# Feed-forward stage: sums and residual moved off VectorE, and a step's work put in another order

## The edit

What moves between engines: the layer-norm sums and sums of squares are made by ScalarE with accumulating activations (`add_rows`, `add_squares`) in place of VectorE's batch-norm instructions. The softmax sum, its reciprocal and the weights are made by GpSimd (`soft_weights`). The residual row is added in PSUM by a product with the identity at the head of `project`, and ScalarE copies the result out (`copy_out`).

What changes in form: a weigh unit is one VectorE operation over both halves (128x1024) in place of two. A score product is split into two of 256 columns each. What changes in order: a step of TensorE begins at weights unit 2, with units 0 and 1 of the next step at its end; scores, inner products and the projection, cut into quarters (the first quarter in the same step, and the second in two pieces), stand between the units. Indices of step n+1 are turned ahead of unit 7 of step n. VectorE, ScalarE and GpSimd follow with orders of their own, and layer norm runs three steps ahead.

```diff
-        AA = [[bank(f"f_AA{s}{c}") for c in range(2)] for s in range(2)]
+        AA = [ctx.enter_context(nc.psum_tensor(f"f_AA{s}", [128, 2, 512], F32)) for s in range(2)]
...
                 c, f = k // 2, k % 2
-                nc.tensor.matmul(WK[:], zT[:, par, c * TP:c * TP + TP], wc[:, 512 * f:512 * f + 512], start=True, stop=False)
-                nc.tensor.matmul(WK[:], ones[:], bias[:, 512 * f:512 * f + 512], start=False, stop=True).then_inc(s_ready.sem, 1)
+                for q in range(2):
+                    nc.tensor.matmul(WK[:, 256 * q:256 * q + 256], zT[:, par, c * TP:c * TP + TP],
+                                     wc[:, 512 * f + 256 * q:512 * f + 256 * q + 256], start=True, stop=False)
+                    mm = nc.tensor.matmul(WK[:, 256 * q:256 * q + 256], ones[:],
+                                          bias[:, 512 * f + 256 * q:512 * f + 256 * q + 256], start=False, stop=True)
+                mm.then_inc(s_ready.sem, 1)
 
...
 
-            def project(n, par, c):
-                if c == 0:
+            def project(n, par, c, some):
+                if c == 0 and some[0] == 0:
                     upto(pe, aa_taken[0], n, aa_taken[0].per)
-                    upto(pe, half_weighed, n, 1)
+                    upto(pe, aa_taken[1], n, aa_taken[1].per)
                     upto(pe, added, n, 0)
-                else:
-                    upto(pe, aa_taken[1], n, aa_taken[1].per)
-                for k in range(NP):
+                    pe.wait_ge(hr_loaded[par], 16 * (n // 2 + 1))
+                if some[0] == 0:
+                    nc.tensor.matmul(OT[:, c * DIM:c * DIM + DIM], ident[:], hr[:, par, c, :], start=True, stop=False)
+                for k in some:
                     mm = nc.tensor.matmul(OT[:, c * DIM:c * DIM + DIM], act_in[:, par, k, c * TP:c * TP + TP], wu[:, k, :],
-                                          start=(k == 0), stop=(k == NP - 1))
-                if c == 1:
+                                          start=False, stop=(k == NP - 1))
+                if c == 1 and some[-1] == NP // 2 - 1:
+                    mm.then_inc(drained.sem, 1)
+                if c == 1 and some[-1] == NP - 1:
                     mm.then_inc(out_ready.sem, 1)
 
...
             for n, pair, par, has1, has2, behind in steps(pe):
+                weights(n, 2)
+                if has2:
+                    scores(n + 2, par, 0)
                 if behind:
-                    project(n - 1, 1 - par, 0)
-                turn_cols(n, n + 1 if has1 else n)
+                    project(n - 1, 1 - par, 0, range(16, 24))
+                if has2:
+                    scores(n + 2, par, 1)
                 if behind:
-                    inner(n, par, range(INNER[-2], INNER[-1]))
-                    project(n - 1, 1 - par, 1)
-                for u in range(UNITS):
-                    weights(n, u)
-                    if has2:
-                        if u == 1:
-                            turn_z(n + 2)
-                        elif 2 <= u < 6:
-                            scores(n + 2, par, u - 2)
-                    if has1 and u >= 2:
-                        inner(n + 1, 1 - par, range(INNER[u - 2], INNER[u - 1]))
-            project(NS - 1, (NS - 1) % 2, 0)
-            project(NS - 1, (NS - 1) % 2, 1)
+                    project(n - 1, 1 - par, 0, range(24, 32))
+                weights(n, 3)
+                if has2:
+                    scores(n + 2, par, 2)
+                weights(n, 4)
+                if has2:
+                    scores(n + 2, par, 3)
+                if behind:
+                    project(n - 1, 1 - par, 1, range(0, 16))
+                weights(n, 5)
+                if has1:
+                    inner(n + 1, 1 - par, range(0, 4))
+                weights(n, 6)
+                if behind:
+                    project(n - 1, 1 - par, 1, range(16, 32))
+                if has1:
+                    turn_cols(n + 1, n + 2 if has2 else n + 1)
+                weights(n, 7)
+                if has1:
+                    inner(n + 1, 1 - par, range(4, 10))
+                    weights(n + 1, 0)
+                    inner(n + 1, 1 - par, range(10, 13))
+                project(n, par, 0, range(0, 16))
+                if has1:
+                    weights(n + 1, 1)
+                    inner(n + 1, 1 - par, range(13, 16))
+                if n + 3 < NS:
+                    turn_z(n + 3)
+            project(NS - 1, (NS - 1) % 2, 0, range(16, 32))
+            project(NS - 1, (NS - 1) % 2, 1, range(0, 16))
+            project(NS - 1, (NS - 1) % 2, 1, range(16, 32))
 
         @block.scalar
...
 
+            def add_rows(fr, par):
+                if fr:
+                    upto(act, nmean_done, fr - 1, 1)
+                for c in range(2):
+                    last = nc.scalar.activation(junk[:, c], hx[:, par, c, :], ACT.Identity, accum_out=sums[:, c:c + 1])
+                last.then_inc(sums_done.sem, 1)
+
+            def add_squares(fr, par):
+                upto(act, nmean_done, fr, 1)
+                if fr:
+                    upto(act, veps_done, fr - 1, 1)
+                act.sem_inc(spare, 1)
+                for c in range(2):
+                    last = nc.scalar.activation(junk[:, 2 + c], hx[:, par, c, :], ACT.Square, bias=nmean[:, c:c + 1],
+                                                accum_out=squares[:, c:c + 1])
+                last.then_inc(squares_done.sem, 1)
+
+            def copy_out(n, par):
+                upto(act, out_ready, n, 1)
+                nc.scalar.copy(hr[:, par].rearrange("p c d -> p (c d)"), OT[:, 0:2 * DIM]).then_inc(added.sem, 1)
+
...
                 for k in some:
+                    if fr >= 2 and k == 0:
+                        upto(act, drained, fr - 2, 1)
+                    if fr >= 2 and k == NP // 4:
+                        upto(act, out_ready, fr - 2, 1)
                     upto(act, inner_ready, fr, k + 1)
...
             for n, pair, par, has1, has2, behind in steps(act):
-                copy_cols(n, par)
+                if has1:
+                    key_numbers(n + 1)
+                for k in range(4):
+                    if has2:
+                        copy_scores(n + 2, par, k)
+                if has1:
+                    exps(n + 1)
+                if n + 3 < NS:
+                    act.wait_ge(hx_loaded[1 - par], 16 * ((n + 3) // 2 + 1))
+                    add_rows(n + 3, 1 - par)
+                if has1:
+                    relu(n + 1, 1 - par, range(0, 4))
                 if behind:
-                    relu(n, par, range(INNER[-2], INNER[-1]))
-                if has2:
-                    act.wait_ge(hx_loaded[par], pair * 16 + 32)
-                    normalise(n + 2, par)
-                    copy_z(n + 2, par)
-                if has1 and behind:
-                    upto(act, out_ready, n - 1, 1)
-                    act.sem_inc(spare, 1)
-                for u in range(2, UNITS):
-                    if has2 and 2 <= u < 6:
-                        copy_scores(n + 2, par, u - 2)
-                    if has1:
-                        if u == 2:
-                            key_numbers(n + 1)
-                        if u == UNITS - 1:
-                            exps(n + 1)
-                        relu(n + 1, 1 - par, range(INNER[u - 2], INNER[u - 1]))
+                    copy_out(n - 1, 1 - par)
+                if n + 3 < NS:
+                    add_squares(n + 3, 1 - par)
+                if has1:
+                    copy_cols(n + 1, 1 - par)
+                    relu(n + 1, 1 - par, range(4, 10))
+                if n + 3 < NS:
+                    normalise(n + 3, 1 - par)
+                if has1:
+                    relu(n + 1, 1 - par, range(10, 16))
+                if n + 3 < NS:
+                    copy_z(n + 3, 1 - par)
+            copy_out(NS - 1, (NS - 1) % 2)
...
             def add_up(fr):
                 met(fr)
                 mark(V.tensor_tensor(half[:, 0:4], pick[:, 0:4], pick[:, 4:8], ALU.add))
-                upto(dve, exp_done, fr, 1)
-                V.tensor_reduce(esum[:, 0, :], ex[:, 1], axis=AX.X, op=ALU.add).then_inc(dve_step.sem, 1)
-                n_step[0] += 1
-                upto(dve, dve_step, fr, n_step[0] - 1)
+                met(fr)
                 mark(V.tensor_tensor(half[:, 4:6], half[:, 0:2], half[:, 2:4], ALU.add))
-                upto(dve, dve_step, fr, n_step[0] - 1)
-                V.reciprocal(esum[:, 1, :], esum[:, 0, :]).then_inc(dve_step.sem, 1)
-                n_step[0] += 1
-                upto(dve, dve_step, fr, n_step[0] - 1)
+                met(fr)
                 mark(V.tensor_tensor(got[:].rearrange("p d r -> p (d r)"), half[:, 4], half[:, 5], ALU.add))
 
             def places(fr):
 
-                upto(dve, dve_step, fr, n_step[0] - 1)
-                V.tensor_tensor(wcol[:].rearrange("p (c k h) -> p c h k", c=2, k=TK),
```

(208 more changed lines are left out.)

47 lines of the change are left out of this document (28 added, 19 removed).

## The program it belongs to

```python
x = layernorm(h)
q = (x @ Wq + bq).reshape(-1, 8, 128)
q1, q2 = q[..., :64], q[..., 64:]
s1 = einsum('bhc,hnc->bhn', q1, keys[:, 0])        # 64 scores per head and side
s2 = einsum('bhc,hnc->bhn', q2, keys[:, 1])
s1t, i1 = top_k(s1, 8)
s2t, i2 = top_k(s2, 8)
all_scores = (s1t[..., :, None] + s2t[..., None, :]).reshape(-1, 8, 64)
all_idx = (i1[..., :, None] * 64 + i2[..., None, :]).reshape(-1, 8, 64)
scores, best = top_k(all_scores, 8)
indices = take_along_axis(all_idx, best, axis=-1)  # 8 of 4096 rows per head
inner = einsum('bd,bhkd->bhk', x, w_down[indices])
vals = relu(inner) * softmax(scores, axis=-1)
out = h + einsum('bhk,bhkd->bd', vals, w_up[indices])
```

## The kernel as it stood

| what | value |
|---|---|
| median time of 3 runs | 7587.62 us (7584.79 to 7591.33) |
| the profiled execution: its own time, its span | 7579.68 us, 7577.9 us |
| mean granted TensorE clock | 0.92 |
| busy over the span: PE, PEld, DVE, ACT, POOL | 6384.9, 4881.8, 6667.7, 3260.5, 1882.3 us |
| start of the first and the last copy of turned indices (one a step) | 4920.9 us, 7526.4 us |
| one weights unit on TensorE (96 products of L1405) | 1.36 to 1.37 us |
| one copy on ScalarE: scores, indices, weights' parts (means) | 585, 372, 495 ns |
| one residual addition on VectorE (mean) | 413 ns |
| stage in front of the feed-forward stage ends | about 4875 us |

### Its profile

How to read it: one execution, slowest core, us unless ns; L and a number is a source line. 1 busy time by engine, 2 the same in 40 slices (tenths; PEclk the granted TensorE clock), 3 DMA queues, 4 the chain that set the end, 5 groups by cost and what they waited for, 6 DMA issues and landing times. The chain is left out here.

```text
span 7577.9 us, 210914 instructions
## 1 busy us (share of the span) xinstructions
PE 6384.9 (84%) x81726; PEld 4881.8 (64%) x81726; DVE 6667.7 (88%) x24235; ACT 3260.5 (43%) x6997; POOL 1882.3 (25%) x2655
## 2 busy tenths in 40 slices
PE   9799999999999997277777777689898898989888
PEld 9566666666666665155555555467777777777777
DVE  1788888888888886799999999699999999999998
ACT  0466666666666664155555555322222222222222
POOL 0223232222322222344444444201010110101010
PEclk9899999999999999588888888789999999999998
DMA  7222222222222221000000000100000000000000
GB/s 213 57 65 55 61 64 56 64 58 62 58 59 61 54 66 29 2 5 4 5 4 5 4 5 4 36 9 9 11 9 11 11 9 11 9 11 9 11 11 7
DMA packets 335660, 245.52 MB, mean 32 GB/s; under 512 B 36150, under 2 KB 333401, under 8 KB 334332
## 3 DMA queue, kind: packets, MB, share of 16 engines
q1 hardware_dynamic: 334716, 232.82, 11.3%
HBM read 61.50 MB, written 13.04 MB: 10 GB/s over the span
## 5 line engine op out<-in xcount | busy, mean ns | idle before, releaser
L580 DVE TENSOR_REDUCE negmax<-S 99x4 f32<-99x788 f32 x1024 | 995.7, 972 | 188.1 <-PE S L344 184.4
L467 ACT ACTIVATE probs<-ST 99x792 f32<-99x792 f32 x1024 | 850.5, 831 | 585.2 <-PE ST L354 571.2
L1393 PE MATMUL f_IN<-f_zT,f_wd 128*128 128x256 f32 x3200 | 821.1, 404 | 0.0
L1405 PE MATMUL f_AA<-f_hotp,f_hot 64*128 64x32 bf16 x38400 | 549.9, 175 | 281.2 <-DVE f_act L1667 235.3
L1405 PEld LDWEIGHTS f_AA<-f_hotp,f_hot 64*128 64x128 bf16 x38400 | 513.1, 94 | 381.3 <-issue 364.3
L1418 PEld LDWEIGHTS f_OT<-f_wu,f_act 128*128 128x128 f32 x6400 | 732.4, 192 | 6.0 <-issue 0.9
L1418 PE MATMUL f_OT<-f_wu,f_act 128*128 128x128 f32 x6400 | 733.0, 275 | 0.8 <-issue 0.8
L1393 PEld LDWEIGHTS f_IN<-f_zT,f_wd 128*128 128x128 f32 x3200 | 592.5, 197 | 145.3 <-issue 50.5
L344 PE MATMUL S<-ks,qs 96*99 96x198 bf16 x4096 | 546.7, 256 | 149.0 <-DVE negmax L580 139.0
L879 PE MATMUL a_SC<-a_kT,a_qm 128*128 128x198 f32 (+1 forms) x1716 | 500.4, 458 | 197.3 <-ACT a_kT L957 174.5
L1470 ACT ACTIVATE f_act<-f_IN 128x512 f32<-128x512 f32 x800 | 477.8, 597 | 424.1 <-PE f_IN L1393 424.1
(11 more groups left out here) (185 smaller groups left out, 12741.9 us busy)
## 6 DMA issues: line engine op xcount, KB each, us to landing
qs<-parts SPq DMA_DIRECT2D x768, 99.0 KB, 2.2
ks<-parts SPq DMA_DIRECT2D x768, 99.0 KB, 2.2
xbuf<-x_in SPq DMA_DIRECT2D x64, 588.0 KB, 4.5
f_hx<-tokens SPq DMA_DIRECT2D x50, 128.0 KB, 3.3
f_hr<-tokens SPq DMA_DIRECT2D x50, 128.0 KB, 3.2
out<-f_hr SPq DMA_DIRECT2D x50, 128.0 KB, 1.8
qs<-mrows SPq DMA_DIRECT2D x256, 9.3 KB
tokens<-h SPq DMA_DIRECT2D x64, 49.5 KB
```

What stands on the lines that cost most here:

```text
L467: A.activation(probs[:, p].rearrange("p h k w -> p h (k w)"), ST[:, :, 0:2 * W], ACT.Exp, scale=float(HD) ** -0.5).then_inc(st_taken, 1)
L580: V.tensor_reduce(negmax[:, j, :, 2 * p:2 * p + 2].rearrange("p q h -> p h q"), S[:, :, 0:2 * W].rearrange("p h (q k) -> p h q k", q=2)[:, ...
L1393: mm = nc.tensor.matmul(IN[k % 2][:, m * STEP:m * STEP + STEP], wd[:, 2 * k + m, :], zT[:, par, :], start=True, stop=True)
L1405: mm = nc.tensor.matmul(AA[slot][c][:, t * NP:t * NP + NP], hot[64 * c:64 * c + 64, g % 2, tt // TL, :, tt % TL], hotp[64 * c:64 * c + 64, ...
```

## On the chip

The kernel needs nearly the same time, 0.44% more.

The changed kernel takes 7621.87 us (median of 5 runs, 7616.98 to 7625.11) against 7591.19 us of the kernel before in the same sessions: ratio 1.0044, 95% interval 1.0031 to 1.0057. It is slower by some 30 us, where 98 us less were forecast. The profiled executions span 7615.2 and 7577.9 us, 37.3 apart.

What follows compares the result with a forecast made beforehand. VectorE was taken to bound each feed-forward step: 51.2 us a step, 2.0 saved, times 49, is 98 us off, giving 7490 us, 8 times in 10 between 7420 and 7570 (faster 0.84, within 0.2% 0.06, slower 0.10).

Steps and rivals of the forecast that it cites:

- The forecast step of 51.2 us: Feed-forward stage: a step comes to 50.6 to 51.8 us, say 51.2 in place of 53.2, so 2.0 saved.
- VectorE's work: Feed-forward step: VectorE's work falls to about 48.3 us as statistics, residual add and softmax operations leave and weighings are fused.
- the 2.8 us in which VectorE stood before: Waits in VectorE's step: 2.1 us for TensorE before weighing products, 0.7 for ScalarE's index copy; most should go.
- The fused weighing: VectorE, each step: sixteen weighings of 0.68 us become eight of twice the size, an estimated 1.21 us each.
- the rest was put at 1.5 us: Off VectorE per step: layer-norm statistics 0.81 us, residual add about 0.4, softmax sum, reciprocal and product perhaps 0.25.
- VectorE as the bound, with its old waits gone: Feed-forward step: VectorE, busy 504 of 532 us, bounds it; the new order takes most of its 2.8 us of waits away.
- The wait for the turned indices: Next step's first comparison: 7.7 us chain from the fifth weighing against 5.3 of VectorE work, a new wait near 2.4.
- Gaps between dependent operations: VectorE's softmax sum, reciprocal and product mostly fill gaps between dependent additions, so moving them gives perhaps 0.25 us a step.
- its growth: TensorE, each step: two residual products and split score products add some 0.7 us, making about 49 us of work.
- The sum multiplied a step by 49: Feed-forward stage: 2.0 us saved a step, times 49, gives 98 us.
- The way to a slower kernel: Longer ScalarE and GpSimd chains delay turned indices 5 us, TensorE's queue passes it on: 54 us a step; slower 0.10.

## Looking back

### Why the prediction was wrong

The forecast was 7490 us; 7622 us were measured against 7591 before. The arithmetic of the work held, and the step that failed is the one from work to time: that VectorE, with 2 us less to do, would also be rid of most of its waits. The forecast step of 51.2 us was 48.3 of VectorE's work, 2.4 of a new wait for the turned indices and 0.5 for everything else. Measured are 53.45 us: 48.31, 2.02 and, in place of the 0.5, 3.12. Of the 3.12, 1.56 are waits to weigh (1.10 of them for a relu that the new order makes late) and 1.56 are nearly all gaps between VectorE's own operations. The prediction counted as waits all of the 2.8 us in which VectorE stood before; 0.8 us of it were such gaps already. The start of the stage added 15 us more.

**VectorE's work: right.** It was put at 48.3 us a step, and its busy time is 48.31 us (50.17 before). The fused weighing was estimated at 1.21 us and took 1.214. The single terms were less good than their sum: a step's weighings were to save 0.5 us and saved 0.9 (10.3 to 9.4 us of busy time), and the rest was put at 1.5 us and comes to 1.0. The two misses cancel, which is luck.

**VectorE as the bound, with its old waits gone: wrong, and this is the main cause.** A step is a ring. VectorE frees a buffer of weights in PSUM, TensorE fills it and goes on to the projection and the transposes, ScalarE copies the indices, VectorE makes the next one-hot group and weighs again; the inner products pass through ScalarE's relu to the same weighing. The chain of work that ended last shows the changed kernel's ring (start, length, what):

```profile
6103.03 3.78 PE f_OT L1425 x32
6106.88 0.22 issue
6107.10 0.88 ACT f_junk L1506 x4
6107.98 0.26 ACT f_idx L1536
6108.24 0.40 ACT f_part L1537
6108.67 0.70 DVE f_hotc L1698
6109.44 1.64 issue
6111.07 2.28 DVE f_hot L1713
6113.36 1.14 DVE f_act L1723
6114.50 0.14 issue
6114.63 1.37 PE f_AA L1411 x96
6116.00 2.88 PE f_IN L1399 x12
6118.88 0.22 PE f_OT L1423 x2
6119.10 3.57 PE f_OT L1425 x32
6122.68 1.30 PE f_AA L1411 x96
6123.97 2.89 PE f_IN L1399 x12
6126.89 0.61 ACT f_act L1530
6127.56 1.10 issue
6128.66 1.22 DVE f_act L1723
```

The two long pieces named "issue" are VectorE's own work by the timeline: 1.64 us is the second one-hot operation (L1708, from 6109.40), 1.10 us the first of two weighings (from 6127.52, right behind the relu's end). The chain passes from TensorE through ScalarE to VectorE twice in a step. The first pass has the moved squares in it (0.88 us, L1506) and ends in the wait for indices; the second has the last inner products behind a quarter of the projection and ends in the wait for a relu. VectorE stands 3.58 us a step for other engines, against 2.24 before. That order and not work made the loss is shown by edits that change order alone. With the index copy ahead of the output copy and the squares, the kernel took 7590.7 us; with the last three pairs of inner products ahead of the projection's quarter 7574.2; with both, and a better order of GpSimd's start, 7517.8 us, 0.991 of the kernel before, at the same 48.4 us of VectorE work a step. In steps at TensorE's full clock the first order saved 0.73 us of 53.09, the second 1.17 and both 1.92, so the two waits lie one behind the other. Most of the gain that was forecast was there to be had, and the order of the engines' programs hid it.

**The wait for the turned indices: right.** It was derived at 2.4 us a step from the chain behind the fifth weighing and measured 2.02. With the index copy first it fell by 0.5 us; with the last inner products first, which lets VectorE arrive sooner, it grew by 0.5.

**The relu's wait: missed.** The prediction looked for a new wait only at the index copy. The last three pairs of inner products had moved behind a quarter of the projection and a weights unit (3.6 and 1.3 us on TensorE), the first weighing needs all relus, and that cost 1.10 us a step on VectorE and, behind it, 1.8 us on TensorE. Moving them alone gave 48 us.

**Gaps between dependent operations: missed.** The prediction saw that the softmax operations stood in such gaps, and put their worth at 0.25 us; the chain without them is 0.36 us shorter, and with them put back the kernel took 23 us more. But it did not count what the change exposes. Time that is neither busy nor a wait for another engine rose from 0.76 to 1.56 us a step, 39 us in 49 steps, against 54 for the relu's wait. Seven gaps opened. Three (0.46 us, ahead of the last two additions and of L1683) were filled by the softmax operations before, three (0.44 us, ahead of L1653, L1666 and L1674) by weighings that stood between the rank operations, and one (0.16 us, ahead of the pairs' index search) by a hot group and weighings; the one among the layer-norm statistics (0.18 us) is gone. No run put the weighings back between the rank operations, so what these gaps cost in time is not shown.

The Trainium skill, "VectorE: DVE Perf Modes", section "The DRAIN you can't avoid", says that chaining without semaphores saves nothing, and adds that an operation that is not held starts earlier. Held means there something else than waiting for a result: it goes by the group of partitions in which the operands start (section "Two Vector instructions with no wait between them"). This case's trace agrees with the second half: in the kernel with the softmax back on VectorE an addition that does not need the reduction ahead of it starts 0.09 us before that has ended. It does not bear out the first half: an operation that waits by a semaphore for the one ahead starts 0.15 us behind its end, and for this chain the measurement decides.

**TensorE: its growth was under-sized, and it did not matter alone.** Some 0.7 us more work a step was put down; its busy time rose from 47.9 to 50.3. Of this the halved scores make about 1.2 us (four a step, each 1.68 us in place of 1.37 at the full clock): with whole scores TensorE was busy 46 us less in a stretch of 2128 us, waited 48 us more for the weighing, and the kernel took 7631 us. That is slower or equal, never the 61 us faster that TensorE's work as the bound would have given. Each of its 45 inner steps had a stretch at the lower clock, against 36 in the changed kernel, and such steps took as long as there, 53.81 us against 53.76.

**The start: missed.** The sum multiplied a step by 49 and left the ends alone. The first weighing came 14.8 us later after the stage's first transposition, 77 us in place of 62. GpSimd's program now puts three layer norms ahead of the first pairs, and the third waits until ScalarE has copied the second step's scores. In the changed kernel's timeline (start, length, idle before and its releaser):

```profile
4911.53 0.22 POOL L1780 TENSOR_SCALAR f_nmean<-f_sums 128x2 f32<-128x2 f32 x1 [17.97 <-ACT f_junk L1497]
...
4914.14 1.95 POOL L1835 TENSOR_TENSOR f_pairs<-f_top 128x1024 f32<-128x1024 f32 x1
4916.23 2.12 DVE L1635 MAX8 f_best<-f_pairs 128x8 f32<-128x64 f32 x16 [13.79 <-POOL f_pairs L1835]
```

With the pairs ahead of that layer norm VectorE's work on them began 13.9 us sooner, the first weighing 6.1 us sooner, and the kernel took 7614 us. What holds the other 8.7 us of the start stays open.

**The way to a slower kernel** named in the prediction was the right mechanism with one half of it: it had the turned indices held back by 5 us and the wait passed on by TensorE, 7628 us. The indices were held back by 2.0 us only, and the relu, the gaps and the start did the rest. That its 7628 us lies near the measured 7622 is luck.

### What to carry to other kernels

When two engines are each busy nine tenths of a step and each runs a fixed program, a step's length can be that of the ring of hand-overs, as it was here, so work taken off one engine is worth what it shortens that ring, and a new order has to be checked at each buffer that is handed back: who is the last to feed this operation, and what stands ahead of the feeder in its own program. The cheapest test is an edit that changes order alone, such as moving one group of instructions ahead of another, and its reading is the list of waits: a wait that vanishes without another growing by as much is time gained. Count the first and the last steps apart when prologue programs change.

### What the runs showed of the hardware

GpSimd's power operation on 128x16 values, in place of VectorE's reciprocal of 0.25 us, took 3.1 us, and the product behind it 1.7 us in the mean (0.44 to 2.47) where VectorE took 0.38. Neither stands in the chain of work that ended last, of which GpSimd has 0%.

TensorE's granted clock fell to its lower level, 1.2 of 2.4 GHz, in short stretches behind some waits and not behind others. Two stretches of the changed kernel (columns as in the first window above) both follow a wait of 1.82 us for the step's first weighing; the same work follows in both, a weights unit, a score and a piece of the projection:

```profile
6075.00:6083.00 8.00, 7.89 (x120) 6.21 (x120) 7.81 (x51) 0.58 (x1) 0.40 (x1) 0.62 0.02 4
6129.00:6137.00 8.00, 8.00 (x139) 6.16 (x136) 7.81 (x51) 1.17 (x2) 0.40 (x1) 1.00 0.01 3
```

In the first, the 16 products of L1425 took 3.78 us, in the second 2.05. A step of the changed kernel with such a stretch took 53.76 us in the mean, one without 53.09. From 5000 to 7128 us the mean clock was 0.93 before, 0.95 after, and 0.98 with the three orders. The Trainium skill, "TensorE: Matmul & The Clock Gate", section "What's actually happening", has these same two levels, set by how busy the array has been. The rows agree in part: from 5000 to 7128 us the kernel with the three orders waits least (107 us on TensorE) and has the highest clock, but the one with the index copy first waits 108 us and has 0.95.
